# Value products moved in front of the scores, and a last step in another order

## The edit

In the loop, the third part of step t's value products (chunks 8 to 11) is issued at the start of step t + 2, ahead of its first scores; the first part is issued in step t + 1 ahead of its second scores and the second part ahead of its third scores. The semaphore of those products counts parts instead of steps. VectorE normalises step t - 1 ahead of the third subtraction of step t. In the last step, the normalise of the step before follows the last subtraction, the last value products go to a bank of the scores, and the output products stand in another order; ScalarE splits the output weights earlier and the third group's attention later. GpSimd begins its part of the end after the maximum of step 13 has been spread.

```diff
@@ -203,6 +203,8 @@
 
         LAST = T - 1
 
+        PARTS = [range(i * SH, (i + 1) * SH) for i in range(NQ)]
+
         LO_V = (0, 1, 3, 5)
 
         def piece(b, i):
@@ -234,6 +236,9 @@
                 return None
             u, (was, j) = (t, parts(t)[n - 2]) if n >= 2 else (t - 1, parts(t - 1)[n + 4])
             return (k_ready, u * NQ + j + 1) if was == "k" else (v_ready, u * NV + j + 1)
+
+        def o_bank(t):
+            return ps_keys[:, 0] if t == LAST else ps_o
 
         def scores(t, chunks):
             return p_ring[0:SC, t % 2, :, chunks, :]
@@ -375,7 +380,9 @@
             def times_v(t, chunks=range(NCH)):
                 g = t % NG
                 if chunks[0] == 0:
-                    if t:
+                    if t == LAST:
+                        pe.wait_ge(scores_ready, SH * NQ * T)
+                    elif t:
                         pe.wait_ge(att_ready, t)
                     if g % 2 == 0:
                         pe.wait_ge(v_ready, (t + 2) * NV)
@@ -387,12 +394,12 @@
                     for h in range(2):
                         for j in range(NJ):
                             mm = nc.tensor.matmul(
-                                ps_o[32 * j:32 * j + 32, h * L:(h + 1) * L],
+                                o_bank(t)[32 * j:32 * j + 32, h * L:(h + 1) * L],
                                 v_sb[0:SC, g // 2, c, g % 2 * NJ + j, HD * h:HD * h + 32],
                                 p_ring[0:SC, t % 2, j, c, h * L:(h + 1) * L],
                                 start=(c == 0 and h == 0), stop=(c == NCH - 1), skip_group_check=True)
-                if chunks[-1] == NCH - 1:
-                    mm.then_inc(pv_done, 1)
+                    if c % SH == SH - 1:
+                        mm.then_inc(pv_done, 1)
 
             def out_product(i, g):
                 if i == 0 and g == 0:
@@ -442,12 +449,17 @@
 
             pe.wait_ge(consts_set, 1)
             for t in range(LAST):
-                for i in range(NQ):
+                if t >= 2:
+                    times_v(t - 2, PARTS[2])
+                score(t, 0)
+                project_k(t + 1, 0)
+                for i in range(1, NQ):
+                    if t:
+                        times_v(t - 1, PARTS[i - 1])
                     score(t, i)
                     project_k(t + 1, i)
-                    if t:
-                        times_v(t - 1, range(i * SH, (i + 1) * SH))
                 if t == LAST - 1:
+                    times_v(LAST - 2, PARTS[2])
                     score(LAST, 0)
                 project_v(t + 1, 0, 3)
                 turn_top(t)
@@ -458,19 +470,19 @@
                     score(LAST, 1)
                 project_v(t + 1, 19, 24)
 
+            score(LAST, 2)
             out_product(0, 0)
+            times_v(LAST - 1)
             out_product(0, 1)
-            score(LAST, 2)
-            times_v(LAST - 1)
+            turn_top(LAST)
             out_product(0, 2)
-            turn_top(LAST)
+            spread_top(LAST)
             out_product(0, 3)
             out_product(1, 0)
-            spread_top(LAST)
             out_product(1, 1)
             add_residual()
+            times_v(LAST)
             out_product(1, 2)
-            times_v(LAST)
             out_product(1, 3)
 
         @block.scalar
@@ -495,7 +507,7 @@
                 g = t % NG
                 act.wait_ge(vproj_done, t * NV + n + 1)
                 if t >= NG and g % 2 == 0 and n == 0:
-                    act.wait_ge(pv_done, t - 2)
+                    act.wait_ge(pv_done, NQ * (t - 2))
                 if t == 1 and n == 0:
                     act.wait_ge(c_lo_ready, 2)
                     act.wait_ge(c_lo_ready_v, len(LO_V))
@@ -507,7 +519,7 @@
             def evict_scores(t, i):
                 act.wait_ge(keys_done, t * NQ + i + 1)
                 if t >= 2:
-                    act.wait_ge(pv_done, t - 1)
+                    act.wait_ge(pv_done, NQ * (t - 2) + i + 1)
                 if t == 0 and i == 0:
                     act.wait_ge(mask_ready, 1)
                 for c in range(SH):
@@ -585,11 +597,12 @@
                     split_wo_hi(0)
                     split_att_hi(slice(0, NG), slice(0, TR), 2 * NG)
                 evict_v(t + 1, 0)
+                if t == LAST - 1:
+                    for i in range(1, NG):
+                        split_wo_hi(i)
                 if ahead:
                     split_hi(b + 1, 3)
                 exps(t, 0)
-                if t == LAST - 1:
-                    split_wo_hi(1)
                 evict_v(t + 1, 1)
                 if t < LAST - 1:
                     exps(t, 1)
@@ -602,13 +615,11 @@
             exps(LAST - 1, 1)
             exps(LAST - 1, 2)
             evict_scores(LAST, 2)
-            split_wo_hi(2)
-            split_wo_hi(3)
             for g in range(2):
                 split_att_hi(g, slice(TR, NX), T - NG + g + 1)
-            split_att_hi(2, slice(TR, NX), T - 1)
             for i in range(NQ):
                 exps(LAST, i)
+            split_att_hi(2, slice(TR, NX), T - 1)
 
             act.wait_ge(consts_set, 1)
             nc.scalar.activation(first_root[:, :], eps[:, :], ACT.Sqrt)
@@ -681,12 +692,12 @@
 
             def normalise(t):
                 b, g = divmod(t, NG)
-                dve.wait_ge(pv_done, t + 1)
-                nc.vector.tensor_scalar(o_swap[:, 0], ps_o[:, 0:L], odd_mask, None, ALU.mult).then_inc(
+                dve.wait_ge(pv_done, NQ * (t + 1))
+                nc.vector.tensor_scalar(o_swap[:, 0], o_bank(t)[:, 0:L], odd_mask, None, ALU.mult).then_inc(
                     den_odd_ready, 1)
                 dve.wait_ge(den_odd_ready, t + 1)
                 nc.vector.scalar_tensor_tensor(
-                    out=o_swap[:, 1], in0=ps_o[:, L:PW], scalar=even_mask, in1=o_swap[:, 0],
+                    out=o_swap[:, 1], in0=o_bank(t)[:, L:PW], scalar=even_mask, in1=o_swap[:, 0],
                     op0=ALU.mult, op1=ALU.add).then_inc(den_ready, 1)
                 dve.wait_ge(den_ready, t + 1)
                 nc.vector.stream_shuffle(o_swap[:, 2], o_swap[:, 1], SWAP).then_inc(den_swapped, 1)
@@ -694,15 +705,15 @@
                 nc.vector.reciprocal(o_rec[:, :], o_swap[:, 2]).then_inc(rec_ready, 1)
                 dve.wait_ge(rec_ready, t + 1)
                 nc.vector.scalar_tensor_tensor(
-                    out=o_odd[:, :], in0=ps_o[:, L:PW], scalar=odd_mask, in1=o_rec[:, :],
+                    out=o_odd[:, :], in0=o_bank(t)[:, L:PW], scalar=odd_mask, in1=o_rec[:, :],
                     op0=ALU.mult, op1=ALU.mult).then_inc(odd_ready, 1)
                 nc.vector.scalar_tensor_tensor(
-                    out=ps_o[:, 0:L], in0=ps_o[:, 0:L], scalar=even_mask, in1=o_rec[:, :],
+                    out=o_bank(t)[:, 0:L], in0=o_bank(t)[:, 0:L], scalar=even_mask, in1=o_rec[:, :],
                     op0=ALU.mult, op1=ALU.mult).then_inc(even_ready, 1)
                 dve.wait_ge(odd_ready, t + 1)
                 dve.wait_ge(even_ready, t + 1)
                 nc.vector.scalar_tensor_tensor(
-                    out=att[:, g, b * L:(b + 1) * L], in0=ps_o[:, 0:L], scalar=bv_sb[:, g:g + 1],
+                    out=att[:, g, b * L:(b + 1) * L], in0=o_bank(t)[:, 0:L], scalar=bv_sb[:, g:g + 1],
                     in1=o_odd[:, :], op0=ALU.add, op1=ALU.add).then_inc(att_ready, 1)
 
             def split_wk_lo(i):
@@ -749,18 +760,18 @@
                     split_lo(b + 1, 0)
                     split_lo(b + 1, 1)
                 round_top(t, 2)
-                if t == LAST:
-                    normalise(t - 1)
                 if ahead:
                     split_lo(b + 1, 2)
                 row_top(t)
                 shift(t, 0)
                 shift(t, 1)
+                if t and t < LAST:
+                    normalise(t - 1)
+                shift(t, 2)
+                if t == LAST:
+                    normalise(t - 1)
                 if ahead:
                     split_lo(b + 1, 3)
-                shift(t, 2)
-                if t and t < LAST:
-                    normalise(t - 1)
 
             def statistics(i, rows):
                 nc.vector.bn_stats(stats[0:TR, i], rows).then_inc(stats_ready, 1)
@@ -828,6 +839,8 @@
                 nc.gpsimd.tensor_tensor(att_lo[:, groups, rows], att[:, groups, rows],
                                         att_hi[:, groups, rows].bitcast(F32), ALU.subtract).then_inc(att_lo_ready, 1)
 
+
+            pool.wait_ge(spread_done, T - 2)
             pool.wait_ge(wo_loaded, 32)
             pool.wait_ge(x_in, 16)
             nc.gpsimd.tensor_tensor(y[0:TR], y[0:TR], bo_out[0:TR, :].unsqueeze(1).to_broadcast([TR, NT, D]),
```

## The computation

```python
Q = (x @ Wq.T + bq).reshape(B, 56, 32, 16)
K = (context @ Wk.T + bk).reshape(B, 1500, 32, 16)
V = (context @ Wv.T + bv).reshape(B, 1500, 32, 16)
scores = einsum('blhd,bvhd->bhlv', Q, K) / sqrt(16)
attn = softmax(where(mask != 0, scores, -inf), axis=-1)
y = x + einsum('bhlv,bvhd->blhd', attn, V).reshape(B, 56, 512) @ Wo.T + bo
out = (y - mean(y)) / sqrt(var(y) + 1e-5) * ln_g + ln_b
```

## The kernel as it stood

| | us |
|---|---|
| median of 3 runs (lowest to highest) | 441.89 (441.02 to 443.03) |
| the profiled execution | 441.48 |
| its span on the slowest core | 439.6 |
| PE (TensorE) busy | 407.4 (93%) |
| DVE (VectorE) busy | 296.2 (67%) |
| ACT (ScalarE) busy | 271.6 (62%) |
| POOL (GpSimd) busy | 24.6 (6%) |
| cores, shortest and longest span | 435.9, 439.6 |

### One profiled run, no edit

One profiled execution on the slowest core, in us unless ns is written; L12 is line 12 of the kernel. 1 busy time (PEld: TensorE's weight loads), 2 busy tenths in 40 slices (PEclk: granted clock), 3 DMA queues, 4 the chain that ended last, 5 costly groups with the idle time before them and its releaser, 6 DMA issues.

```text
span 439.6 us, 14175 instructions; the slowest of 8 cores (435.9 to 439.6 us)
## 1 busy us (share of the span) xinstructions
PE 407.4 (93%) x6489; PEld 354.1 (81%) x6489; DVE 296.2 (67%) x383; ACT 271.6 (62%) x378; POOL 24.6 (6%) x20
## 2 busy tenths in 40 slices
PE   0899999999999999999999999999989999999652
PEld 0698888989798988989798988889788988889531
DVE  2333665878776575869776675879786576847884
ACT  3543575685839384785838394776828394757652
POOL 1231000000000000000000000000020000004402
PEclk9999999999999999999999999999999999999996
DMA  6990000022400000022300000025300000000001
GB/s 167 253 321 18 0 3 3 1 66 78 143 1 1 3 3 2 1 97 63 127 1 1 3 1 3 2 97 138 121 1 3 1 3 1 2 3 1 4 1 43
DMA packets 5725, 19.65 MB, mean 45 GB/s; under 512 B 738, under 2 KB 866, under 8 KB 5410
## 3 DMA queue, kind: packets, MB, share of 16 engines
q1 hardware_dynamic: 5666, 18.75, 14.2%
HBM read 18.28 MB, written 0.46 MB: 43 GB/s over the span
## 4 chain that ended last, share of the span: by engine, by line
PE 78%; DVE 12%; DMA 4%; ACT 3%; issue 2%; SPq 0%; DVEq 0%
PE ps_keys L353 10%; PE ps_o L389 9%; PE ps_k L312 6%; PE ps_v L335 6%; PE ps_v L337 6%; PE ps_v L336 6%; DVE p_ring_sb L678 5%; PE ps_k L314 5%; PE ps_k L313 5%; PE ps_v L312 4%; PE ps_v L314 3%; PE ps_k L335 3%; PE ps_v L313 3%; PE ps_k L337 3%; PE ps_k L336 3%; DMA p_ring_sb<-wvT 2%
## 5 line engine op out<-in xcount | busy, mean ns | idle before, releaser
L515 ACT ACTIVATE p_ring_sb<-ps_keys,mask_bias_sb 125x448 f32<-125x448 f32 x192 | 106.5, 645 | 22.7 <-PE ps_keys L353 22.7
L643 DVE TENSOR_TENSOR best_sb<-p_ring_sb,best_sb 125x896 f32<-125x896 f32 x64 | 69.9, 1093 | 65.5 <-ACT p_ring_sb L515 62.1
L521 ACT ACTIVATE p_ring_sb<-p_ring_sb 125x1792 f32<-125x1792 f32 x48 | 82.1, 1713 | 42.5 <-DVE p_ring_sb L678 42.5
L678 DVE TENSOR_TENSOR p_ring_sb<-p_ring_sb,ps_m 125x1792 f32<-125x1792 f32 x48 | 94.4, 2017 | 12.2 <-PE ps_m L371 12.2
L335 PE MATMUL ps_v<-wv_hi_sb,c_hi_sb 128*125 128x256 f32 x248 | 72.6, 293 | 0.0
L337 PE MATMUL ps_v<-wv_hi_sb,c_lo_sb 128*125 128x256 f32 x248 | 69.7, 281 | 0.0
L336 PE MATMUL ps_v<-wv_lo_sb,c_hi_sb 128*125 128x256 f32 x248 | 69.7, 281 | 0.0
L389 PEld LDWEIGHTS ps_o<-p_ring_sb,v_sb_sb 125*32 125x32 f32 x3072 | 40.5, 110 | 20.3 <-issue 15.9
L353 PE MATMUL ps_keys<-q_sb_sb,k_sb_sb 32*125 32x112 f32 x1536 | 54.7, 279 | 0.0
L503 ACT COPY v_sb_sb<-ps_v 125x512 f32<-125x512 f32 x31 | 18.1, 582 | 56.4 <-PE ps_v L337 56.4
L389 PE MATMUL ps_o<-p_ring_sb,v_sb_sb 125*32 125x56 f32 x3072 | 47.3, 214 | 4.4 <-ACT p_ring_sb L521 3.5
(11 more groups left out here) (105 smaller groups left out, 556.3 us busy)
## 6 DMA issues: line engine op xcount, KB each, us to landing
raw_sb<-ctxT SPq DMA_DIRECT2D x21, 500.0 KB, 4.2
v_sb_sb<-ctxT SPq DMA_DIRECT2D x3, 500.0 KB, 10.9
p_ring_sb<-wvT SPq DMA_DIRECT2D x2, 512.0 KB, 13.5
p_ring_sb<-wqT SPq DMA_DIRECT2D x1, 1024.0 KB, 14.9
wo_out_sb<-woT SPq DMA_DIRECT2D x1, 1024.0 KB, 5.7
p_ring_sb<-wkT SPq DMA_DIRECT2D x1, 768.0 KB, 15.6
p_ring_sb<-xT SPq DMA_DIRECT2D x1, 448.0 KB, 12.5
y_sb<-x_rows SPq DMA_DIRECT2D x1, 448.0 KB, 7.5
```

The source lines that it names most:

```text
L515: nc.scalar.activation(scores(t, i * SH + c), ps_keys[0:SC, :, c * PW:(c + 1) * PW], ACT.Identity, bias=mask_bias[0:SC, at:at + 1]).then_i ...
L521: nc.scalar.activation(some, some, ACT.Exp).then_inc(exp_done, 1)
L643: nc.vector.tensor_tensor(best[0:SC], scores(t, slice(c, c + 2)), scores(t, slice(0, 2)) if c == 2 else best[0:SC], ALU.max).then_inc(pair ...
L678: nc.vector.tensor_tensor(some, some, ps_m[0:SC, 0:NJ * PW].rearrange("p (j n) -> p j n", j=NJ).unsqueeze(2).to_broadcast([SC, NJ, SH, PW] ...
```

## Forecast, written ahead of the run

TensorE was taken to bound the kernel, busy almost without a gap through fifteen of sixteen steps. Terms +7.5 -2.5 -0.9 -1.3 -1.8 = +1.0 us gave 442.9 us, range 438.4 to 446.5.

## Measured

About level: a run takes 0.49% more time than it did.

| | before | changed |
|---|---|---|
| median of 16 runs | 442.22 us | 444.57 us |
| ratio, changed to before | | 1.0049 (95% interval 1.0029 to 1.0068) |
| slowest core's span in the profile | 439.6 us | 441.7 us |
| spans of the eight cores | 435.9 to 439.6 us | 438.1 to 441.7 us |

The changed kernel is slower by half a per cent, about 2.2 us. One run of each kernel took far longer (457.57 us before, 487.76 us changed); the ratio leaves both out.

The account below looks back on a forecast made before the run.

Parts of the forecast that it names:

- The main cause: End of each loop step: the third part's block hides the column maximum; without it TensorE waits about 0.4 us.
- The size of that loss: Loop steps: ten moved steps lose about 0.4 us each, three more 1.2 us each, together about +7.5 us.
- The way to a faster kernel: Loop: third scores' maximum comes fast enough, waits about 3 us in all, savings stand, 438.5 us; faster by over 0.5%: 0.27.
- The mechanism of the three special steps: Steps where ScalarE splits the next context: VectorE's third subtraction follows the normalise, ScalarE reaches third scores late; 1.2 us each.
- The saved switch of tile form: Block in front of scores: saves one switch between full and 32-wide tiles, 0.2 us in thirteen steps, -2.5 us.
- The waits for the normalised values: Loop: these waits of 0.9 us go, since the normalise has a whole projection to finish in.
- GpSimd's addition: The 1.2 us wait for the top during GpSimd's output-bias addition goes as that addition moves, about -1.3 us.
- The last step: Normalise leaves the gap after the top, top shortens from 1.57 towards 0.63 us; some 1.8 of 3 us gained.

## Review

### Why the prediction was right about the direction and short in the size

The forecast was 442.9 us, slower by 1.0 us; measured were 444.57 us, slower by about 2.2, inside the range but at more than twice the forecast loss.

**The main cause was named and is shown.** The third part of the value products, a block of about a microsecond, had stood between TensorE's third scores and its transposes of the column maximum. VectorE needs that time: the maximum ended 0.71 us before the transposes started. Moved to the front of the step two later, the block covers nothing, and TensorE, which had waited only four times in steps 1 to 14, stood waiting for the maximum in each of 13 steps. With everything of the change kept but the transposes issued nine matmuls later, the kernel took 437.7 us instead of 444.57, and steps 1 to 13 together took 7.6 us less. With the block alone put back behind the third key projection the kernel took 439.58 us. Both lift the wait, in two ways, and both make the kernel faster than before.

**The size of that loss** was forecast as +7.5 us, from 0.4 in ten steps and 1.2 in three. Measured, against the kernel with the later transposes: 7.6 us in all. An ordinary step lost 0.38 to 0.51 us, the three special ones 1.03 to 1.05. Step 0 of the kernel before, which never had such a block, already showed it: its transposes came 0.53 us behind the last product, where the others came after 0.12. This was the most useful row for the forecast. The way to a faster kernel that the forecast kept open (waits of 0.25 us, about 3 us in all) took that row's listed idle time for the whole cost. The idle times listed were near it, 0.26 to 0.31 us, but they are less than what a step lost.

**The mechanism of the three special steps was wrong, though the figure was near.** In the three steps in which ScalarE also splits the next context, the forecast had VectorE's third subtraction late behind the normalise, and through it ScalarE late to the third scores. The transposes there waited for the maximum as long as in any other step (about 0.58 us from start to start, elsewhere 0.53 to 0.56). The extra time was a second wait, for the diagonal matrix from which TensorE spreads the maximum: a subtraction of 1.20 us, tied to ScalarE's split of the next context, stood between the maximum and its reduction. It had stood there in the kernel before too, where the later transposes covered it (the reduction began 0.76 us after them, now 1.38). That 1.2 us a step came out near the measured 1.04 is luck. With that subtraction moved behind the diagonal, these steps fell from 25.38 to 24.71 us.

**The saved switch of tile form** was forecast at 0.2 us in 13 steps, -2.5. Between the kernel with the block put back and the one with the block in front of the scores and no waits, it was 0.18 us in the best steps and 1.6 us in all. Here 0.9 us of the miss lies: the forecast took 0.2 us for every step, and the steps gave 0.08 to 0.18. The timeline of the kernel before shows where 0.2 can come from: ahead of the block its first product starts 0.32 us after the last key product, where the next product otherwise starts after 0.23, and behind the block the second value-projection product starts 0.22 us after the first instead of 0.12. In front of the scores neither is seen. Why most steps gave less, no run says, and that the change of form is the cause is an inference from the order of instructions. The Trainium skill, "TensorEngine Tiling (Array Packing)", Key Properties, says that a change of tiling mode makes TensorE drain; the trace agrees in so far as it shows about 0.1 us at such a change.

**The waits for the normalised values** were forecast at -0.9 us, their listed idle time. The three steps with such a wait became 0.36 us shorter each, against the kernel before, when the whole change but the block's move was in, so -1.1.

**GpSimd's addition** was forecast at -1.3 us and gave -1.45: the one line that delays it, added alone to the kernel before, shortened step 11 from 26.20 to 24.75 us. VectorE's maximum had taken 2.68 us beside it, and takes 0.62 without. The Trainium skill, "SBUF — State Buffer", Who interferes with whom, says that a VectorE instruction with two SBUF inputs contends with a GpSimd instruction that reads SBUF. That maximum has two such inputs, and the trace agrees: it ended 0.49 us after the addition did. Seven cores of the kernel before show this stretch; on the eighth the maximum had started 0.19 us ahead of the addition, and it took 0.63 us.

**The last step** was forecast at -1.8 us and gave -1.34 (last step and rest: 40.32 us before, 38.98 changed; medians of the cores). What the forecast said happened: the maximum took 0.74 us instead of 1.57, the gap to its reduction fell from 2.18 to 0.72 us, and the normalise and the statistics took part of it back behind the subtractions. What it left out is the clock. In the new order the first output products and the value products are done before the transposes. TensorE idled 2.64 us, worked for 1.3, and idled 1.60 again, and its granted clock, 1.00 until then, was 0.74 and then 0.50 in the next two stretches of 4 us. From the start of the spreading to the subtraction that waits for it took 1.15 us instead of 0.71, on all eight cores of both kernels. That 0.44 us is as much as the difference to the forecast; since the 1.8 us was a rough estimate ("some 1.8 us of 3"), the match is no proof that nothing else was missed. That the spreading ran at the low clock is read from the traces. Why the clock was low there is open: before, it fell as well on seven of the eight cores, only earlier, where the normalise hid it, and no run was made with TensorE's idle time filled.

With the measured terms the sum is +7.6 - 1.6 - 1.1 - 1.45 - 1.34 = +2.1 us, against a measured 2.2 (the steps added up give 2.0). **The step that failed** is the credit side: the forecast took -6.5 us for the four gains, and they gave -5.5. Most of that is the block's place in front of the scores, put at -2.5 and measured at -1.6, and the last step, put at -1.8 and measured at -1.34. With the loss at 7.6, only a small remainder of two large terms was left, so a miss of one microsecond in the gains doubled the result.

### What to carry to other kernels

In an in-order engine that is never idle, a block of work also serves as the time in which another engine prepares the next operand. Before moving it, take the time from the producer's end to the consumer's start: here 0.71 us, of which 0.06 us pass in any case, against a block of about 1.05 us, so the move had to lose about 0.4 us a step unless the consumer moved too. The change was right in its idea and lacked one step: with the transposes three pieces later the kernel is 1% faster than before instead of 0.5% slower. And when a change has several parts, price them step by step from the trace: here losses of 7.6 us hid gains of 5.5.

### What the runs showed of the hardware

- A wait's listed idle time is less than its cost on TensorE: the transposes listed 0.26 to 0.31 us of idle, and the ordinary steps lost 0.38 to 0.51. The lost time is about the distance of starts (0.53 to 0.56 us instead of 0.12), plus about 0.05 for the transposes, which take 0.64 instead of 0.59 us behind a wait.
- Which of the two started first decided who was slowed. GpSimd's addition stretched VectorE's column maximum of step 11 from 0.62 to about 2.7 us on seven cores, even where it had started only 0.14 us earlier (core 4: 316.68 and 316.82); with the maximum 0.19 us ahead (core 5: 318.13 and 318.32) the maximum took its usual time.
- The same fall of TensorE's clock costs nothing or 0.4 us, by what else the chain waits for. Before, five cores ran the last transposes at the low level, in 1.03 to 1.04 us instead of 0.59, and the last step took 20.80 to 20.82 us on all eight, because the reduction waited for the normalise anyway. In the new order nothing stands between, and such cores took up to 19.11 us instead of 18.66.
- Where the clock falls differs from core to core under one program. Before, with TensorE idle for 2.77 and 1.50 us about some 3 us of work, it held at 1.00 on core 1 through both, while on the seven others it fell around the transposes. What decides it is open.
- With the third part put back, the clock fell ahead of the transposes on six cores (on the slowest one it was granted 0.89 in the stretch in which the maximum is made, then 0.50), and the four transposes themselves took longer. TensorE's timeline there:

```profile
413.90 1.08 PE L369 MATMUL ps_m<-const_sb,top_sb 125*112 125x125 f32 x4 [2.65 <-DVE top_sb L663]
414.64 0.77 PE L415 MATMUL ps_k<-wk_hi_sb,wv_hi_sb 128*112 128x512 f32 x1
```

They took 1.08 us instead of the 0.64 on the slowest core of the changed kernel, after the same idle time of 2.65 us. This goes with a last step of 19.10 us instead of 18.67, in the median of the cores. It isn't a mark of that order of products: two cores of the changed kernel had it too (19.05 and 19.11 us), and two of the kernel with the block put back did not (18.66).
